# Queries and keys rotated to 64 rows, two batches transposed together, retention in array halves; squares summed by ScalarE

**Profiler page.** How to read it: one execution, slowest core, us unless ns; L and a number is a source line. 1 busy time by engine, 2 the same in 40 slices (tenths; PEclk the granted TensorE clock), 3 DMA queues, 4 the chain that set the end, 5 groups by cost and what they waited for, 6 DMA issues and landing times.

```text
span 549.5 us, 8769 instructions
## 1 busy us (share of the span) xinstructions
PE 503.1 (92%) x3433; PEld 317.1 (58%) x3433; DVE 400.4 (73%) x768; ACT 267.1 (49%) x497; POOL 204.0 (37%) x151
## 2 busy tenths in 40 slices
PE   3589579838999999999999999999999999999996
PEld 0326346625566666667676667676757576767552
DVE  0577494499888888888888888888888987563510
ACT  2221123314464646464646465656564646463663
POOL 1010200345737373636464645455555543110100
PEclk9778859958999999999999999999999999999999
DMA  8894001010101011101111111101020000010000
GB/s 302 288 411 119 1 1 60 1 59 1 61 20 60 20 60 21 61 19 60 21 55 26 42 38 33 49 23 58 11 68 2 20 1 19 2 21 1 20 19 19
DMA packets 26324, 29.85 MB, mean 54 GB/s; under 512 B 22284, under 2 KB 22540, under 8 KB 25644
## 3 DMA queue, kind: packets, MB, share of 16 engines
q1 hardware_dynamic: 25852, 28.78, 16.7%
q10 hardware_dynamic: 432, 0.52, 0.3%
HBM read 24.51 MB, written 4.79 MB: 53 GB/s over the span
## 4 chain that ended last, share of the span: by engine, by line
PE 84%; DVE 7%; issue 2%; POOL 2%; DMA 2%; ACT 1%; SPq 0%; DVEq 0%; POOLq 0%; ACTq 0%
PE yb L604 22%; PE zb L586 12%; PE zb L587 10%; PE mb L524 5%; PE mb L468 5%; PE mb L485 3%; PE mb L493 3%; PE mb L568 3%; PE mb L517 3%; PE mb L540 3%; PE mb L510 2%; PE mb L552 2%; PE mb L557 2%; PE mb L647 2%; PE zb L647 2%
## 5 line engine op out<-in xcount | busy, mean ns | idle before, releaser
L266 POOL TENSOR_TENSOR h<-h,prod 128x512 f32<-128x512 f32 x91 | 125.2, 1376 | 112.8 <-DVE prod L832 105.1
L350 ACT ACTIVATE hid<-zb 128x512 f32<-128x512 f32 (+1 forms) x264 | 136.8, 592 | 39.9 <-PE zb L587 39.8
L604 PE MATMUL yb<-hid,w_t 128*64 128x512 f32 (+1 forms) x528 | 131.2, 603 | 0.0
L586 PE MATMUL zb<-f_t,w_hi 128*128 128x512 f32 (+1 forms) x264 | 113.3, 430 | 1.2 <-ACT hid L350 1.2
L258 POOL TENSOR_TENSOR st<-st,neghalf 128x8 f32<-128x8 f32 (+1 forms) x34 | 53.5, 1577 | 162.9 <-DVE st L806 162.9
L587 PE MATMUL zb<-f_t,w_lo 128*128 128x512 f32 (+1 forms) x264 | 103.4, 392 | 0.0
L832 DVE TENSOR_TENSOR prod<-xt,wd 128x768 f32<-128x768 f32 x96 | 91.2, 994 | 0.4 <-DMA wd<-wdd 0.4
L586 PEld LDWEIGHTS zb<-f_t,w_hi 128*128 128x128 f32 x264 | 49.8, 189 | 37.2 <-ACT hid L350 16.3
L604 PEld LDWEIGHTS yb<-hid,w_t 128*64 128x64 f32 x528 | 31.8, 137 | 43.9 <-issue 29.7
L587 PEld LDWEIGHTS zb<-f_t,w_lo 128*128 128x128 f32 x264 | 50.2, 190 | 5.9 <-issue 0.2
L306 ACT ACTIVATE sq<-xm 128x512 f32<-128x512 f32 (+1 forms) x34 | 20.6, 608 | 56.2 <-DVE xm L800 56.2
(11 more groups left out here) (116 smaller groups left out, 719.4 us busy)
## 6 DMA issues: line engine op xcount, KB each, us to landing
xt<-xs SPq DMA_DIRECT2D x16, 792.0 KB, 4.2
out<-o_t SPq DMA_DIRECT2D x32, 128.0 KB
ximg<-x SPq DMA_DIRECT2D x2, 1024.0 KB, 7.0
ximg<-x SPq DMA_DIRECT2D x1, 2048.0 KB, 8.7
tabq_t<-tabq SPq DMA_DIRECT2D x1, 1792.0 KB, 14.3
tabk_t<-tabk SPq DMA_DIRECT2D x1, 1792.0 KB, 17.7
wd<-wdd SPq DMA_DIRECT2D x8, 144.0 KB, 3.1
wdd<-wsb SPq DMA_DIRECT2D x4, 144.0 KB
```

Source lines behind the costliest of these rows:

```text
L266: pool.tensor_tensor(acc, prod[:, 0] if a == 1 else acc, prod[:, a], ALU.add).then_inc(pool_sum, 1)
L350: act.activation(hid[:, s % 8, 0:w], zb[hidden(f, s) % 3][:, 0:w], ACT.Gelu).then_inc(hid_sb, 1)
L586: pe.matmul(z[:, 0:w], w1_hi[:, we], f1_t[f % 2][:, cols], start=True, stop=False)
L604: last = pe.matmul(y[D * b:D * b + D, 0:w], w2_t[:, e * D:e * D + D], hid[:, (nb * e + b) % 8, 0:w], start=False, stop=e == E - 1)
```

**Timings so far.**

| what | value |
|---|---|
| time, three runs | 551.87, 549.35, 551.3 us (median 551.3) |
| the profiled execution | 551.5 us, span 549.5 us |
| busy over the span: TensorE, VectorE, ScalarE, GpSimd | 503.1, 400.4, 267.1, 204.0 us |
| TensorE busy in 0 to 60, 60 to 90, 90 to 120 us | 42.53, 19.67, 19.86 us |
| TensorE busy in 200 to 300, 300 to 400, 400 to 500 us | 100.00 us each, granted clock 1.00 |
| VectorE busy in the same three | 86.48, 86.50, 76.65 us |
| ScalarE busy in the same three | 58.19, 55.09, 58.28 us |
| one body, from key transpose to key transpose (L517) | 300.44 to 328.28 us |
| its 32 `pz_mm` products (L552, L557), and what follows | start 309.51 us, next starts at 311.38 us |

**Task.**

```python
h = tok(x)                                           # 9 taps, weights made from x
h = concatenate([cls_tok, h], axis=1)                # (4, 4097, 64)
# retention on z = layernorm(h):
Q = xpos_rope(z @ W_Q); K = xpos_rope(z @ W_K, downscale=True); V = z @ W_V
ret = einsum('bnd,bmd->bnm', Q, K) * D[None]         # D[n, m] = gamma ** (n - m) for n >= m, else 0
h = h + einsum('bnm,bmv->bnv', ret, V)
# experts on layernorm(h): 8 experts, hidden 128, the two best of the gate are kept
h = h + (einsum('teh,ehd->ted', gelu(x @ W1 + b1), W2) + b2, masked and summed over e)
```

**Patch.** Queries are made token by row, as keys are, multiplied by their table (`q_spin`), and the cosine and sine parts are added (`q_fold`), so a query or key has 64 columns. Two batches lie side by side in 128 columns, and one transpose serves both: four for the queries (new), four for the keys (before, eight). A score product then contracts over 64 rows, batch 0 in the upper and batch 1 in the lower half of the array. The state product `du_mm` has half as many matmuls, `pz_mm` takes the state in quarters of the array, and `at_mm` becomes eight products of 64 columns that contract over 64 rows. The scores of both batches are masked in one instruction. ScalarE squares each of the eight groups by itself and gives its sum (`accum_out`), in place of one square and a VectorE reduction; the squares of the second norm stand between three expert activations. The transposed z goes to bank 3 instead of bank 1.

```diff
+            def squares(i, j, lo, hi):
...
+                for k in range(lo, min(hi, w)):
+                    act.activation(sq[i][:, k, :], xm[i][:, k, :], ACT.Square, scale=0.125,
+                                   accum_out=st[i][:, 1, k:k + 1]).then_inc(sumsq[i], 1)
...
-                gelus(0, 2)
-                if is_turn(n):
-                    square(1, n)
-                gelus(2, 8)
+                gelus(0, 3)
+                if is_turn(n):
+                    squares(1, n, 0, 3)
+                gelus(3, 4)
+                if is_turn(n):
+                    squares(1, n, 3, 6)
+                gelus(4, 5)
+                if is_turn(n):
+                    squares(1, n, 6, 8)
+                gelus(5, 8)
...
             def z_mm(t):
                 pe.wait_ge(normed[0], t + 1)
-                if t > 1:
-                    pe.wait_ge(prob_sb, upto(t - 1, 2, 2, 1))
-                token_t(1, ztok[t % 2], t).then_inc(zt_ps, 1)
...
+                if t > 2:
+
+                    pe.wait_ge(f2_sb, upto(t - 2, 2, 2, 1))
+                token_t(z_bank(t), ztok[t % 2], t).then_inc(zt_ps, 1)
+
+            def qk_mm(t, lo):
+
                 for c in range(chunks(t)):
                     cols = slice(c * C, c * C + C)
                     for b in range(batches(t)):
                         half = slice(D * b, D * b + D)
-                        last = pe.matmul(mb[:, b, cols], z_t[half, cols], qk_t[half, P:2 * P], start=True, stop=True)
-                last.then_inc(k_ps, 1)
+                        last = pe.matmul(mb[:, b, cols], z_t[half, cols], qk_t[half, lo:lo + P], start=True, stop=True)
+                return last
+
+            def q_mm(t):
+                pe.wait_ge(z_sb, t + 1)
+                pe.wait_ge(h2_done, t)
+                qk_mm(t, 0).then_inc(q_ps, 1)
+
+            def k_mm(t):
+                pe.wait_ge(q_mul, t + 1)
+                qk_mm(t, P).then_inc(k_ps, 1)
...
+            def rot_t(bank, rot, t):
                 for c in range(chunks(t)):
-                    last = pe.transpose(mb[:, b, c * C:c * C + C], kd[:, b, c, :], ident[:, :])
...
+                    last = pe.transpose(mb[:, bank, c * C:c * C + C], rot[:, c].rearrange("p b d -> p (b d)"), ident[:, :])
...
+            def score_mm(t):
+                pe.wait_ge(qt_sb, t + 1)
+                pe.wait_ge(kt_sb, t + 1)
                 for c in range(chunks(t)):
                     cols = slice(c * C, c * C + C)
-                    last = pe.matmul(mb[:, b, cols], k_t[:, b, cols], q_t[:, b, cols], start=True, stop=True)
+                    for b in range(batches(t)):
+                        half = slice(D * b, D * b + D)
+                        last = pe.matmul(mb[:, b, cols], k_t[half, cols], q_t[half, cols], start=True, stop=True)
                 last.then_inc(sc_ps, 1)
...
-                for b in range(2):
-                    for c in range(CPT):
-                        k = CPT * b + c
-                        for half in (0, D):
-                            last = pe.matmul(mb[half:half + D, 2, k * D:k * D + D], kd[:, b, c, half:half + D],
-                                             z[:, 2 * c + b, :], start=True, stop=True)
+                for c in range(CPT):
+                    for b in range(2):
+                        last = pe.matmul(mb[D * b:D * b + D, 2, c * D:c * D + D], kr[:, c, b, :], z[:, 2 * c + b, :],
+                                         start=True, stop=True)
...
+                for g in range(CPT // 2):
+                    out = slice(g * C, g * C + C)
+                    for b in range(2):
+                        for e in range(2):
+                            c = 2 * g + e
+                            pe.matmul(mb[D * e:D * e + D, b, out], ztok[t % 2][:, 2 * c + b, :], prob[:, b, c, :],
+                                      start=True, stop=False)
+                    for b in range(2):
+                        half = slice(D * b, D * b + D)
+                        for e in range(2):
+                            c = 2 * g + e
+                            u = u_car[half, :] if c == 0 else u_in[half, c, :]
+                            last = pe.matmul(mb[D * e:D * e + D, b, out], u, q_t[half, c * C:c * C + C],
+                                             start=False, stop=True)
...
-                for c in range(CPT):
-                    cols = slice(c * C, c * C + C)
-                    last = pe.matmul(mb[:, 3, cols], at_sb[:, cols], wv_t[:, :], start=True, stop=True)
+                for g in range(CPT // 2):
+                    for b in range(2):
+                        col = NT // 2 + (2 * g + b) * D
+                        for e in range(2):
+                            half = slice(D * e, D * e + D)
+                            last = pe.matmul(mb[:, e, col:col + D], at_sb[half, b, g * C:g * C + C], wv_t[half, :],
+                                             start=True, stop=True)
...
-            def norm_sum(i, j):
-                w = width(j)
-                dve.wait_ge(squared[i], j + 1)
-                dve.tensor_reduce(st[i][:, 1, 0:w], sq[i][:, 0:w, :], AX.X, ALU.add).then_inc(sumsq[i], 1)
...
+            def folded(prod_t, dst, t, done):
...
+                one, two = (prod_t[:, :, :, k:k + D].rearrange("p b c d -> p c b d") for k in (0, D))
+                dve.tensor_tensor(dst[:, :, :, :], one, two, ALU.add).then_inc(done, 1)
...
                 if is_turn(t):
-                    q_rot(t)
+                    q_spin(t)
                 if is_turn(n):
                     dve.wait_ge(gt_ps, n)
                     norm_scale(1, n, z2tok)
+                if is_turn(t):
+                    q_fold(t)
                 muls(0, 3)
...
                 if is_turn(t):
-                    k_rotate(t)
-                    k_double(t, 0)
-                    k_double(t, 1)
+                    k_spin(t)
+                    k_fold(t)
...
-                    probs(t, 0)
-                    probs(t, 1)
-                if is_turn(m):
-                    norm_sum(0, m)
+                    probs(t)
```

More of the change, by code:

```diff
@@ L77, in build @@
         h2 = [sb(f"h2_{i}", [P, 8, D]) for i in range(3)]
-        xm = [sb(f"xm{i}", [P, 8, D]) for i in range(2)]
+        xm = [sb(f"xm{i}", [P, 8, D + 1]) for i in range(2)]
         sq = [sb(f"sq{i}", [P, 8, D + 1]) for i in range(2)]
@@ L82, in build @@
         z_t = sb("z_t", [P, NT])
-        q_t = sb("q_t", [P, 2, NT])
+        qm = sb("qm", [P, 2, CPT, 2 * D])
+        qr = sb("qr", [P, CPT, 2, D])
+        q_t = sb("q_t", [P, NT])
         km = sb("km", [P, 2, CPT, 2 * D])
-        kd = sb("kd", [P, 2, CPT, 2 * D])
-        k_t = sb("k_t", [P, 2, NT])
+        kr = sb("kr", [P, CPT, 2, D])
+        k_t = sb("k_t", [P, NT])
         prob = sb("prob", [P, 2, CPT, C])
-        at_sb = sb("at_sb", [P, NT])
+        at_sb = sb("at_sb", [P, 2, CPT // 2 * C])
         u_cls = sb("u_cls", [P, D])
-        u_car = sb("u_car", [P, 2, D])
-        u_in = sb("u_in", [P, CPT, 2, D])
+        u_car = sb("u_car", [P, D])
+        u_in = sb("u_in", [P, CPT, D])
         z2tok = sb("z2tok", [P, 8, D])
@@ L128, in build @@
         h1_first = sem("h1_first")
[L131 to L134, removed]
+        centred, sumsq, rstd, normed = (
+            [sem(f"{n}{i}") for i in (1, 2)] for n in ("centred", "sumsq", "rstd", "normed"))
+        zt_ps, z_sb = sem("zt_ps"), sem("z_sb")
+        q_ps, q_mul, q_rot, qt_ps, qt_sb = (sem(f"q{n}") for n in ("_ps", "_mul", "_rot", "t_ps", "t_sb"))
+        k_ps, k_mul, k_rot, kt_ps, kt_sb = (sem(f"k{n}") for n in ("_ps", "_mul", "_rot", "t_ps", "t_sb"))
         sc_ps, prob_sb, du_ps, u_done = sem("sc_ps"), sem("prob_sb"), sem("du_ps"), sem("u_done")
@@ L163, in is_turn, with z_bank @@
             return first <= t <= LAST
+        def z_bank(t):
+            return 1 if t < 3 else 3
         def pair(t):
@@ L301, in _ @@
             act.dma_start(body_t[:, :], bodyk).then_inc(ld_body, 16)
+            def squares(i, j, lo, hi):
+                w = width(j)
+                if lo == 0:
+                    act.wait_ge(centred[i], j + 1)
+                    if j == 0:
+                        act.wait_ge(guards, 4)
+                for k in range(lo, min(hi, w)):
+                    act.activation(sq[i][:, k, :], xm[i][:, k, :], ACT.Square, scale=0.125,
+                                   accum_out=st[i][:, 1, k:k + 1]).then_inc(sumsq[i], 1)
             def square(i, j):
-                w = width(j)
-                act.wait_ge(centred[i], j + 1)
-                act.activation(sq[i][:, 0:w, 0:D], xm[i][:, 0:w, :], ACT.Square, scale=0.125).then_inc(squared[i], 1)
+                squares(i, j, 0, 8)
             def z_out(t):
@@ L310, in z_out, with qt_out, kt_out @@
                 if t == 0:
-                    act.activation(z_t[0:D, 0:C], mb[0:D, 1, 0:C], ACT.Copy).then_inc(z_sb, 1)
```

(189 more changed lines are left out.)

64 lines of the change are left out of this document (20 added, 44 removed).

**After the run.** Change in run time: +3.8%.

The changed kernel took 572.13 us (median of four, 571.32 to 574.15) against 551.4 us before: a ratio of 1.0375, with a 95% interval of 1.0345 to 1.0405. It is slower by 20.7 us, where 18 us less was forecast.

The account below looks back on a forecast made before the run. TensorE, busy all the time from 200 to 500 us, was taken to bound the kernel: 551.3 - 24 (products) + 4 (wait) + 3 (start) = 534 us. The stated prediction was 533 us, between 519 and 547.

Parts of the forecast that it names:

- the start: First 120 us, bound by latency: the slower squares on ScalarE were to lose some 3 us there.
- The re-tiled retention, the rival: Theory set up for the experiments: folds, wait of transposed z and quarter products slow the loop; no chance given.
- the wait: Loop, before the gate's transposes: slower squares, less the reduction, about eat the slack; a few tenths return per body, 4 us.
- a slack of 1.5 us: Second norm: normalised tokens were ready at 320.37, 1.5 us before TensorE began their transposes at 321.86.
- Its price of the eight squares: ScalarE, each norm: eight squares of 243 ns take 1.9 us against 0.63; twice a body, 2.6 us more.
- strongest way to the other side: Squares cost twice 243 ns, TensorE waits 2 us in 14 bodies, start loses 6: about 561 us; slower had chance 0.10.
- The gain of 24 us on TensorE: Retention in 14 bodies: scores save 0.79 us, state products 0.55, quarter products 0.4; about 1.7 us a body.

**Why the prediction was wrong.**

The prediction took 24 us off for shorter TensorE products, gave 7 us back for the squares on ScalarE (4 in the loop, 3 in the start), and forecast 533 us, a gain. Measured were 572.1 us against 551.4, a loss of 20.7 us.

**The main cause is the squares.** The change replaces one ScalarE square of 128x512 and one VectorE reduction by eight ScalarE squares with an accumulated sum, for each of the two norms. With the old square and reduction put back in the changed kernel, it took 548.1 us, 24 us less; with the eight squares alone put into the kernel before, that one took 571.6 us, as much as the whole change. The re-tiled retention, the rival, is no loss: with the old squares it gains 5 us on the 553.2 us that the kernel before took beside it.

**The step that failed is the wait: a few tenths of a microsecond per body, 4 us in the loop, where it cost 21.** The prediction said that the slower squares would use up a slack of 1.5 us that TensorE had before the gate's transposes, and that only the rest would come back. From the first to the last transpose of the expert outputs the changed kernel took 415.0 us, and 393.8 with the old squares put back. In the middle of the loop a body fell from 29.50 to 27.72 us.

- It treated the wait as TensorE's alone, at one place. Between 200 and 450 us TensorE did not wait once before the gate's transposes. It waited for VectorE behind them: up to 0.8 us a body before the gate's products, and up to 1.5 us before the transposes of the first norm, whose tokens had been ready only 0.06 us before TensorE turned to them and whose slack the prediction did not look at. VectorE's instructions run in the program's order here, and the folds, the taps, the gate and the next norm stand behind its wait for a reciprocal root. Its two waits rose from 0.68 and 0.45 us to 2.31 and 1.81 us a body, more than the two reductions of 0.69 us that it was freed of. So VectorE became idler, at 74 to 77% where it had been 86%, and the body longer. With one norm's old sums put back at a time, the body shrank by 1.45 us for the second and 0.32 us for the first, as that norm's chain did (1.47 and 0.32).
- It named the expert activations that the change sets between the second norm's squares, and gave them no price. By its own figures eight squares at 1.9 us, less the old square of 0.63 and the reduction of 0.69, use up 0.6 us of the slack and not "about that". Two activations stand in the chain with 1.02 us, so that the squares last 3.05 us from first to last. From the centred row to the normalised one the second norm took 4.87 us in the changed kernel and 3.43 us with the old sums; for the first norm, whose eight squares run in one go, it was 3.81 and 3.48 us. With the old sums for the second norm alone the kernel took 553.2 us, 18.9 us back; for the first norm alone 565.8 us, 6.3 us back. That the activations make most of this difference is read from the rows; no run set the second norm's squares in one go.
- Its price of the eight squares, 1.9 us, came near the 2.03 measured, by luck. It took them end to end at 243 ns and left the fetch of the sum as "more if the sums cost extra". The squares take 245 ns and overlap; each sum is an instruction of its own, 188 ns by its record, and a square with its fetch repeats every 0.24 us. The Trainium skill's page "ScalarE: Activation LUTs", in the section "What ACT_TABLE_LOAD costs", gives 186 ns plus 0.833 ns per element for an activation with immediate scale and bias, and about 93 ns of overlap between neighbours: for 65 elements 240 ns, and the trace agrees with 245. The Trainium skill's page names the accumulator output, in the section "What it computes", without a price for its fetch, and by its figures alone eight squares would take an estimated 1.3 us.

The prediction's strongest way to the other side, at 561 us with a chance of 0.10, had squares of twice their cost that TensorE waits for before the gate's transposes, with VectorE idle there too and unable to make it up. Its last part is what happened. Its cause is not: a square with its sum repeats every 0.24 us, no more than the 243 ns of the forecast, the second norm's chain grew mostly by the activations in between, and it cost time through VectorE's order, with TensorE's waits at other places.

**The gain of 24 us on TensorE was too large by half, and half of the rest stayed hidden.** With half of VectorE's tap products left out in both, the new tiling took 538.4 us and the old 550.1: the new products are worth 11.7 us. By their starts the scores went from 1.87 to 1.09 us and the state products from 1.03 to 0.57, 1.24 us together, nearly as forecast (1.34). But the group that takes the carried state in quarters of the array went from 1.87 to 1.99 us where 0.4 us less was forecast, and the output product from 0.92 to 1.04 us where no change was forecast. That makes 1.0 us a body, not 1.7. A body went from 27.83 to 27.13 us, 0.70 less. The remaining 0.3 us lie in the query products (1.06 to 1.09 us) and in expert products between the changed groups (two groups of eight went from 2.05 to 2.14 and from 1.99 to 2.12 us). In the quarter group four products start within 0.02 us of each other, while the whole-height products between them take 0.53 to 0.59 us per eight records, where they took 0.44. The Trainium skill's page "TensorEngine Tiling (Array Packing)", in the section "Key Properties", says that tiles run in parallel and that changing the tiling mode drains the engine; the rows fit both, but no run here isolates the drain.

The prediction counted on these savings "as long as VectorE and ScalarE keep up", and VectorE did not. With its full work, and the old squares, a body of the new tiling lasts 27.72 us, only 0.11 less than before. VectorE was 86% busy before, yet its chain had almost no slack: the eight squares lengthened the two chains of the kernel before by 1.82 us and its body by 1.66, which leaves an estimated 0.2 us.

**The start was right in size.** The prediction had the squares cost 3 us in the first 120 us. The first transpose of expert outputs came at 147.9 us with the old squares put back and at 150.3 in the changed kernel, 2.4 us later; in the kernel before it came at 148.9.

**What to carry to other kernels.**

Before a reduction is moved from a busy engine to an idle one, follow the value that it makes: what counts is the time from its input to its consumer, other work queued in between included, and whether the in-order engine that waits for it still has something to do. A full engine in the profile says what paces the kernel now; a saving there is worth only the slack of the next chain. The busy share does not tell that slack: VectorE was 86% busy, and its chain had an estimated 0.2 us left in a body of 27.83. A saving from splitting the array is to be read from a stretch with the same mixture of tile shapes, not halved on paper.

**What the runs showed of the hardware.**

On ScalarE an activation with an accumulated sum is followed by a second instruction of 188 ns that fetches it; at 65 elements the pair repeats every 0.24 us. Eight of them cost 2.03 us where one square of all 512 columns costs 0.63. On TensorE, score products over 64 rows in two halves of the array took 1.09 us where 1.87 had been needed over 128 rows, but a group of quarter products mixed with whole-height ones gained nothing (1.99 us against 1.87).
